# Attention over fp32 tokens on TensorE: split operands against 64x64 products, with the phases in another order

## The chip, the cores and the metric

One Trainium2 chip, 8 cores, each with its own share of the batch and no traffic between them. The metric is the device time of the slowest core, in microseconds (us). TensorE is PE in the tables (its weight loads are PEld), VectorE is DVE, ScalarE is ACT, GpSimd is POOL, SyncE is SP.

## The reference

A batch of 2048 samples, each with 39 tokens (13 numeric, 26 looked up in tables) of 64 numbers. Three attention layers of two heads, then a linear layer over all tokens and a sigmoid:

```python
def _interact(x, wq, wk, wv, wo, wres):
    Q = (x @ wq.T).reshape(b, f, H, D)
    K = (x @ wk.T).reshape(b, f, H, D)
    V = (x @ wv.T).reshape(b, f, H, D)
    scores = jnp.einsum('bqhd,bkhd->bhqk', Q, K) / jnp.sqrt(jnp.float32(D))
    attn = jax.nn.softmax(scores, axis=-1)
    out = jnp.einsum('bhqk,bkhd->bqhd', attn, V).reshape(b, f, e)
    return out @ wo.T + x @ wres.T
...
x = jnp.concatenate([num_emb, cat_emb], axis=1)
for l in range(L):
    x = _interact(x, W_Q[l], W_K[l], W_V[l], W_O[l], W_Res[l])
logits = x.reshape(x.shape[0], -1) @ W_final.T + b_final
return jax.nn.sigmoid(logits.squeeze(-1))
```

Here b = 2048, f = 39, e = 64, H = 2, D = 32, L = 3.

## The kernel before

A core has 256 samples. Six samples make a group: three (index j) lie side by side in the free dimension, 117 token columns, and two (index t) lie on the two halves of the 128 partitions, 64 numbers each. Two groups (index g) make a chunk; there are 22 chunks, the last with one group. The weights of queries and keys, and of values and output, are multiplied together once at the start, so that a layer of a chunk needs these products on PE, each function with its line in the rows:

- `project_keys` (L398, L399, L402): tokens times the key weights of each head, into `ps_key`.
- `score` (L430): tokens against keys for each of the six (g, j), into `ps_s`.
- `project_values` (L380, `ps_val`), and for the last layer `project_worth` (`ps_worth`), which folds the final linear layer in.
- `turn_probs` (L421): the probabilities transposed into `ps_t`.
- `skip_into` (L380, `ps_y`) and `mix_values` (L445, `ps_y`): the residual product, and on top of it probabilities times values.
- `turn` (L369 to L374): the next chunk's gathered tokens, transposed into `ps_x`.

Tokens and weights are split into a high and a low fp32r part (`x_hi` and `x_lo`, `key_hi` and `key_lo` and so on), and a projection is three products, high x high, low x high, high x low (`by_parts`), over all 128 partitions with weights that hold both t in a block-diagonal form. For the scores the tokens are kept a third time in fp32, spread out with zeros (`x_diag`), and a fourth time for the last layer (`x_end`). So ACT copies each layer's tokens out of PSUM four or five times (`take_x_high`, `take_x_halves`, `take_y_high`, `take_y_halves`, all L601) and DVE subtracts once for the low part (`low_part`, L787).

DVE does the softmax: `maxima` (L766) and `subtract` (L773) per group out of `ps_s`, `sums` (L748), `invert` (L753), `probabilities` (L759), and for the last layer `head_logits`, `head_means`, `add_heads` and `skip_logits`. ACT does the exponentials (L681) and `spread` (L673), which copies the turned probabilities three times into a masked block layout. POOL issues the gathers (three per step) and multiplies (`multiply_worth` L297, `multiply_skip` L287, the numeric tokens).

The order is written out by hand: one loop over steps, in which layer 0 works on chunk `this`, layer 1 on the chunk before (`past1`), layer 2 on `past2`, and the last sums on `past3` and `past4`. Each engine runs its own list of these phases; semaphores join them. There is one `ps_s`, so `score` of one layer waits for `subtract` of the layer ahead of it in PE's order (`scores_taken`).

## Time and profile before

| | us |
|---|---|
| median of 3 runs (271.49 to 272.19) | 271.89 |
| the profiled execution, its own time | 271.56 |
| span of its slowest core, first to last instruction | 269.7 |
| PE busy in that span | 249.4 (92%) |
| ACT busy | 225.1 (83%) |
| DVE busy | 220.1 (82%) |
| POOL busy | 135.8 (50%) |

The spans of the eight cores lie between 268.5 and 269.7 us. The profiled execution takes 1.9 us more than its span, for what lies around the instructions. Busy shares are means over a start (weights, indices, first gathers), a long regular middle and a drain; the middle is what the steps of the loop repeat.

### The profile page before, as it was taken

How to read it: one execution, taken by the hardware profiler on the slowest of the kernel's cores; microseconds unless marked ns; L12 is line 12 of the kernel's file. 1: busy time of each engine (PE TensorE's matmuls, PEld its weight loads, DVE VectorE, ACT ScalarE, POOL GpSimd, SP SyncE). 2: the span in 40 equal slices, each digit the busy share in tenths (PEclk: the TensorE clock that was granted, in tenths of full speed). 3: DMA queues.
4: the chain of work that ended last, by engine and by line, in shares of the span. 5: the costliest groups of instructions: out<-in, count | busy, mean ns of one | idle time of the engine just before them, and what ended most of it. 6: DMA issues, size and time to landing. Idle time of an engine off the chain costs nothing.

```text
span 269.7 us, 7158 instructions; the slowest of 8 cores (268.5 to 269.7 us)
## 1 busy us (share of the span) xinstructions
PE 249.4 (92%) x2657; PEld 233.6 (87%) x2657; DVE 220.1 (82%) x626; ACT 225.1 (83%) x556; POOL 135.8 (50%) x172
## 2 busy tenths in 40 slices
PE   3677999999999999999999999999999999999951
PEld 3566889999999999999999999999999999998841
DVE  6634477888998898898988988998899889898772
ACT  1224589999999999999999999999999999999850
POOL 6788712084473663743835736538447364112220
PEclk9999999999999999999999999999999999999995
DMA  3000100000000000000000000000000000000000
GB/s 72 15 13 17 22 5 6 4 8 6 14 8 8 14 5 10 11 7 11 8 8 14 5 10 12 6 10 9 9 14 8 6 14 0 4 0 4 0 2 0
DMA packets 3012, 2.71 MB, mean 10 GB/s; under 512 B 1850, under 2 KB 1992, under 8 KB 2978
## 3 DMA queue, kind: packets, MB, share of 16 engines
q0 software_dynamic: 2112, 1.77, 3.4%
q8 instruction: 22, 0.36, 0.5%
q10 hardware_dynamic: 249, 0.20, 0.5%
q1 hardware_dynamic: 617, 0.28, 0.4%
q14 instruction: 12, 0.10, 0.1%
HBM read 2.24 MB, written 0.00 MB: 8 GB/s over the span
## 4 chain that ended last, share of the span: by engine, by line
PE 83%; DVE 5%; ACT 4%; POOL 3%; issue 2%; DMA 1%; POOLq 0%; DVEq 0%
PE ps_s L430 20%; PE ps_y L445 15%; PE ps_val L380 10%; PE ps_t L421 8%; PE ps_y L380 6%; PE ps_key L398 6%; PE ps_key L402 5%; PE ps_key L399 5%; PE ps_worth L380 5%; ACT mix L673 2%; DMA key_in<-in_w_key 1%; DVE den L748 1%; ACT probs L681 1%; DVE probs L759 1%; POOL tok_main L237 1%
## 5 line engine op out<-in xcount | busy, mean ns | idle before, releaser
L297 POOL TENSOR_TENSOR gain<-probs,worth 78x468 f32<-78x468 f32 (+1 forms) x22 | 30.3, 1378 | 99.7 <-ACT worth L601 99.7
L430 PE MATMUL ps_s<-keys,x_diag 128*78 128x78 f32 x774 | 66.8, 236 | 2.3 <-issue 1.7
L673 ACT ACTIVATE mix<-ps_t,same 117x312 f32<-117x312 f32 (+1 forms) x132 | 60.4, 513 | 7.4 <-PE ps_t L421 5.8
L430 PEld LDWEIGHTS ps_s<-keys,x_diag 128*78 128x78 f32 x774 | 62.4, 153 | 3.5 <-issue 2.7
L766 DVE TENSOR_REDUCE top<-ps_s 78x6 f32<-78x234 f32 x129 | 45.5, 392 | 17.5 <-PE ps_s L430 16.3
L237 POOL DMA_INDIRECT tok_main<-in_tables,row_main x44 | 45.2, 1028 | 10.3 <-issue 8.4
L748 DVE TENSOR_REDUCE den<-probs 78x12 f32<-78x468 f32 (+1 forms) x66 | 41.0, 623 | 9.6 <-ACT probs L681 7.2
L681 ACT ACTIVATE probs<-probs 78x468 f32<-78x468 f32 (+1 forms) x66 | 38.4, 584 | 12.3 <-DVE probs L773 11.8
L445 PE MATMUL ps_y<-mix,vals 117*64 117x117 f32 x688 | 45.0, 272 | 1.2 <-ACT mix L673 1.0
L773 DVE TENSOR_TENSOR probs<-ps_s,top 78x234 f32<-78x234 f32 x129 | 45.0, 388 | 0.1
L398 PE MATMUL ps_key<-x_hi,key_hi 128*128 128x234 f32 (+1 forms) x132 | 42.0, 318 | 0.5 <-ACT x_hi L601 0.5
L445 PEld LDWEIGHTS ps_y<-mix,vals 117*64 117x64 f32 x688 | 35.2, 137 | 7.1 <-issue 1.9
L601 ACT ACTIVATE keys<-ps_key 128x468 f32<-128x468 f32 (+1 forms) x66 | 36.8, 557 | 2.0 <-issue 0.5
L402 PE MATMUL ps_key<-x_lo,key_hi 128*128 128x234 f32 (+1 forms) x132 | 36.9, 280 | 0.0
L399 PE MATMUL ps_key<-x_hi,key_lo 128*128 128x234 f32 (+1 forms) x132 | 36.9, 279 | 0.0
L601 ACT ACTIVATE x_diag<-ps_y 64x234 f32<-64x234 f32 (+1 forms) x88 | 31.7, 360 | 1.0 <-DVE x_lo L787 0.5
L759 DVE TENSOR_TENSOR probs<-probs,inv 78x468 f32<-78x468 f32 (+1 forms) x44 | 27.8, 632 | 0.8
L421 PE MATMUL ps_t<-ident,probs 78*117 78x78 f32 x172 | 25.9, 273 | 2.4 <-DVE probs L759 2.4
L421 PEld LDWEIGHTS ps_t<-ident,probs 78*117 78x117 f32 x172 | 21.5, 184 | 6.2 <-issue 4.5
L398 PEld LDWEIGHTS ps_key<-x_hi,key_hi 128*128 128x128 f32 x132 | 25.9, 196 | 0.7 <-issue 0.6
L402 PEld LDWEIGHTS ps_key<-x_lo,key_hi 128*128 128x128 f32 x132 | 25.9, 196 | 0.0
L380 PE MATMUL ps_val<-val_hi,x_hi 128*117 128x256 f32 x86 | 25.9, 301 | 0.0
(119 smaller groups left out, 517.7 us busy)
## 6 DMA issues: line engine op xcount, KB each, us to landing
tok_main<-in_tables,row_main POOLq DMA_INDIRECT x44
tok_rest<-in_tables,row_rest POOLq DMA_INDIRECT x22
key_in<-in_w_key ACTq DMA_DIRECT2D x1, 144.0 KB, 3.3
val_in<-in_w_val SPq DMA_DIRECT2D x1, 144.0 KB, 3.3
res_w<-in_wres_t SPq DMA_DIRECT2D x2, 32.0 KB, 2.7
num_in<-in_num ACTq DMA_DIRECT2D x1, 52.4 KB
fin_in<-in_w_fin SPq DMA_DIRECT2D x1, 41.8 KB
cat_sb<-in_cat SPq DMA_DIRECT2D x1, 27.1 KB
```

The source lines that it names most:

```text
L237: pool.indirect_dma_start(out=tok_main[:, c, t, :], out_offset=None, in_=tab_rows, in_offset=bass.IndirectOffsetOnAxis(ap=row_main[:, c, t ...
L380: last = nc.tensor.matmul(out, w_parts[w], x_parts[x], start=(k == 0), stop=(stop and k == 2), skip_group_check=True)
L398: nc.tensor.matmul(to, w_high, high, start=True, stop=False, skip_group_check=True)
L399: nc.tensor.matmul(to, w_low, high, start=False, stop=False, skip_group_check=True)
L402: last = nc.tensor.matmul(to, w_high, low, start=False, stop=True, skip_group_check=True)
L421: last = nc.tensor.transpose(ps_t[0:TOK, k:k + QROWS], probs[n][:, g, h, :, :].rearrange("p j k -> p (j k)"), ident[0:QROWS, 0:QROWS])
L430: last = nc.tensor.matmul(ps_s[0:QROWS, k:k + H * F], x_diag[n][:, g, j, :, :].rearrange("p t q -> p (t q)"), keys[n][:, g, j, :, :].rearr ...
L445: last = nc.tensor.matmul(ps_y[n][E * t:E * (t + 1), g * TOK:(g + 1) * TOK], vals[n][:, g, t, h, :], mix[n][:, g * H + h, :, t, :], start= ...
L601: return nc.scalar.activation(to, of, ACT.Copy)
L673: last = nc.scalar.activation(mix[n][:, 0:k, j, :, :].rearrange("p n t q -> p n (t q)"), mix_t[:, 0:k, 0:QROWS], ACT.Copy, scale=same[0:TO ...
L766: nc.vector.tensor_reduce(top[n][:, g].rearrange("p j h -> p (j h)"), ps_s[0:QROWS, g * J * H * F:(g + 1) * J * H * F].rearrange("p (r k) ...
L773: last = nc.vector.tensor_tensor(probs[n][:, g].rearrange("p h j k -> p j h k"), ps_s[0:QROWS, g * J * H * F:(g + 1) * J * H * F].rearrang ...
```

## The change

- Tokens stay in fp32, one copy a layer (`x[n]`, two buffers by the chunk's parity). `x_hi`, `x_lo`, `x_diag`, `x_end`, the split weights and `low_part` are gone. ACT copies each layer's tokens out of PSUM once (`take_x`, `take_y`).
- Each product works on one half of the partitions (one t) at a time, 64 rows by at most 64 columns of the array: keys and residual as two pieces (t), values, worth, scores and turned probabilities on all four combinations of row half and column half. The turned probabilities are now products with the identity (`matmul`, no longer `transpose`), split at 64 columns (`TILES`). `mix_values` keeps its 117 x 64 pieces, and `turn` its transposes.
- Scores lie on partitions 0 to 38 (group 0) and 64 to 102 (group 1), with t in two PSUM banks, so `maxima` and `subtract` are one instruction of 103 x 468 each instead of two of 78 x 234.
- PSUM: `ps_val` (two banks) serves values and worth, `ps_ty` (two banks) holds both the turned probabilities and the one `ps_y`, `ps_s` has two banks and stays a single buffer.
- The order of phases on PE, ACT and DVE is new, and POOL's gathers wait for a product of PE (`val_done`, `s_done`). On PE phases of equal piece shape stand together; the shape changes into `turn`, into and out of `mix_values` of layer 1, and into and out of `mix_values` of layer 0.
- The row numbers of the first gathers are placed by PE from the raw indices before DVE does its arithmetic on them, and the rest of the setup is rewritten to match.

```diff
-        x_hi = [sb(f"x_hi{n}", [P, G, TOK], F32R) for n in range(L)]
-        x_lo = [sb(f"x_lo{n}", [P, G, TOK], F32R) for n in range(L)]
-        x_diag = [sb(f"x_diag{n}", [P, G, J, T, F]) for n in range(L)]
-        x_end = sb("x_end", [P, G, J, F])
+        x = [sb(f"x{n}", [P, 2, G, TOK]) for n in range(L)]
...
-        ps_key, ps_s, ps_t = bank("ps_key"), bank("ps_s"), bank("ps_t")
-        ps_val, ps_worth = bank("ps_val"), bank("ps_worth")
-        ps_y = [bank(f"ps_y{n}") for n in range(L - 1)]
-        ps_x = bank("ps_x")
...
+        ps_ty = ctx.enter_context(nc.psum_tensor("ps_ty", [P, G, 512], F32))
+        ps_y = ps_ty[:, 1, :]
+        ps_s = ctx.enter_context(nc.psum_tensor("ps_s", [P, T, 512], F32))
+        ps_val = ctx.enter_context(nc.psum_tensor("ps_val", [P, T, 512], F32))
...
                 def project_keys(n, c):
 
-                    ng = groups_in(c)
-                    high, low = x_parts(n, ng)
-                    pe.wait_ge(hi_ready[n], c + 1)
                     for h in range(H):
-                        to = ps_key[:, h * G * TOK:h * G * TOK + even(ng)]
-                        w_high, w_low = flat(key_parts, n, h)
-                        nc.tensor.matmul(to, w_high, high, start=True, stop=False, skip_group_check=True)
-                        nc.tensor.matmul(to, w_low, high, start=False, stop=False, skip_group_check=True)
-                        if h == 0:
-                            pe.wait_ge(lo_ready[n], c + 1)
-                        last = nc.tensor.matmul(to, w_high, low, start=False, stop=True, skip_group_check=True)
+                        for t in range(T):
+                            half = slice(E * t, E * (t + 1))
+                            last = nc.tensor.matmul(ps_key[half, h * G * TOK:h * G * TOK + groups_in(c) * TOK],
+                                                    key_w[half, n, h, :], tokens_of(n, c)[half],
+                                                    start=True, stop=True, skip_group_check=True)
                     last.then_inc(key_done[n], 1)
 
                 def project_values(n, c):
+
                     for g in range(groups_in(c)):
-                        last = by_parts(ps_val[0:TOK, g * T * H * E:(g + 1) * T * H * E], (x_hi[n][:, g, :], x_lo[n][:, g, :]),
-                                        flat(val_parts, n))
+                        for t in range(T):
+                            half = slice(E * t, E * (t + 1))
+                            for first, end in TILES:
+                                last = nc.tensor.matmul(ps_val[first:end, t, g * H * E:(g + 1) * H * E], x[n][half, c % 2, g, first:end],
+                                                        val_w[half, n, :, :].rearrange("p h e -> p (h e)"),
+                                                        start=True, stop=True, skip_group_check=True)
                     last.then_inc(val_done[n], 1)
 
                 def project_worth(c):
-                    ng = groups_in(c)
+
                     for h in range(H):
-                        last = by_parts(ps_worth[0:QROWS, h * G * TOK:h * G * TOK + even(ng)], flat(out_parts, h), x_parts(last_l, ng))
+                        for g in range(groups_in(c)):
+                            for t in range(T):
+                                half = slice(E * t, E * (t + 1))
+                                last = nc.tensor.matmul(ps_val[HALF * g:HALF * g + F, t, h * TOK:(h + 1) * TOK], out_w[half, h, :],
+                                                        x[last_l][half, c % 2, g, :], start=True, stop=True, skip_group_check=True)
                     last.then_inc(val_done[last_l], 1)
 
                 def turn_probs(n, c):
-                    for g in range(groups_in(c)):
+
+                    for t in range(T):
                         for h in range(H):
-                            k = (g * H + h) * P
-                            last = nc.tensor.transpose(ps_t[0:TOK, k:k + QROWS], probs[n][:, g, h, :, :].rearrange("p j k -> p (j k)"),
-                                                       ident[0:QROWS, 0:QROWS])
+                            k = TURNED + (t * H + h) * F
+                            for g in range(groups_in(c)):
+                                rows = slice(HALF * g, HALF * g + F)
+                                for first, end in TILES:
+                                    last = nc.tensor.matmul(ps_ty[first:end, g, k:k + F],
+                                                            probs[n][0][rows, t, h, :, :].rearrange("p j k -> p (j k)")[:, first:end],
+                                                            ident[rows, rows], start=(g == 0), stop=True, skip_group_check=True)
                     last.then_inc(t_done[n], 1)
 
                 def score(n, c):
 
-                    for g in range(groups_in(c)):
-                        for j in range(J):
-                            k = (g * J + j) * H * F
-                            last = nc.tensor.matmul(ps_s[0:QROWS, k:k + H * F], x_diag[n][:, g, j, :, :].rearrange("p t q -> p (t q)"),
-                                                    keys[n][:, g, j, :, :].rearrange("p h k -> p (h k)"),
-                                                    start=True, stop=True, skip_group_check=True)
+                    for j in range(J):
+                        for g in range(groups_in(c)):
+                            for t in range(T):
+                                half = slice(E * t, E * (t + 1))
+                                to = ps_s[HALF * g:HALF * g + F, t, 0:H * TOK].rearrange("p (h j k) -> p h j k", h=H, j=J)
+                                last = nc.tensor.matmul(to[:, :, j, :],
+                                                        x[n][half, c % 2, g, j * F:(j + 1) * F],
+                                                        keys[n][half, g, j, :, :],
+                                                        start=True, stop=True, skip_group_check=True)
                     last.then_inc(s_done[n], 1)
 
                 def skip_into(n, c):
 
-                    ng = groups_in(c)
-                    by_parts(ps_y[n][:, 0:even(ng)], flat(res_parts, n), x_parts(n, ng), stop=False)
+                    for t in range(T):
+                        half = slice(E * t, E * (t + 1))
+                        last = nc.tensor.matmul(ps_y[half, 0:groups_in(c) * TOK], res_w[half, n, :], tokens_of(n, c)[half],
+                                                start=True, stop=False, skip_group_check=True)
+                    last.then_inc(r_done[n], 1)
...
+                def take_x(c):
...
+                    copy(x[0][:, c % 2, 0:ng].rearrange("p g (j f) -> p g j f", j=J),
+                         ps_x[:, token_cols(c)].rearrange("p (g f j) -> p g j f", g=G, j=J)[:, 0:ng]).then_inc(x_ready[0], 1)
...
+                def take_y(n, c):
...
+                    copy(tokens_of(n + 1, c), ps_y[:, 0:groups_in(c) * TOK]).then_inc(x_ready[n + 1], 1)
...
+                    nc.vector.tensor_reduce(top[n][0:rows].rearrange("p t h j -> p t (h j)"),
+                                            ps_s[0:rows, :, 0:J * H * F].rearrange("p t (r k) -> p t r k", k=F),
+                                            AX, ALU.max).then_inc(top_ready[n], 1)
...
+                    nc.vector.tensor_tensor(probs_of(n, c)[0:rows].rearrange("p t h j k -> p t (h j) k"),
+                                            ps_s[0:rows, :, 0:J * H * F].rearrange("p t (r k) -> p t r k", k=F),
+                                            top[n][0:rows].rearrange("p t h j -> p t (h j)").unsqueeze(3).to_broadcast([rows, T, H * J, F]),
+                                            ALU.subtract).then_inc(sub_ready[n], 1)
...
+                        pool.wait_ge(val_done[0], this + 1)
...
+                        pool.wait_ge(val_done[1], past1 + 1)
...
+                        pool.wait_ge(s_done[2], past2 + 1)
```

PE, at the seam between two steps in the middle of the program: `mix_values` of layer 0, then what stands there up to the next step's `score` of layer 0. Names are output <- moving, stationary; the last numbers are the output's size, in brackets the semaphores waited for. Before:

```order
L445 MATMUL ps_y<-mix,vals 64x117 [waits mix_ready0,val_ready0]
L445 MATMUL ps_y<-mix,vals 64x117 x7
L421 MATMUL ps_t<-ident,probs 117x78 [waits p_ready1,mix_ready0]
L421 MATMUL ps_t<-ident,probs 117x78 x3
L380 MATMUL ps_worth<-x_hi,out_hi 78x234 [waits val_ready2,parts_made]
L380 MATMUL ps_worth<-x_lo,out_hi 78x234
L380 MATMUL ps_worth<-x_hi,out_lo 78x234
L380 MATMUL ps_worth<-x_hi,out_hi 78x234
L380 MATMUL ps_worth<-x_lo,out_hi 78x234
L380 MATMUL ps_worth<-x_hi,out_lo 78x234
L430 MATMUL ps_s<-keys,x_diag 78x78 [waits sub_ready2,key_ready0,diag_ready0]
L430 MATMUL ps_s<-keys,x_diag 78x78 x5
```

and in the changed kernel, where `score` of layer 2 stands ahead of `mix_values`:

```order
L439 MATMUL ps_s<-keys,x 39x2x39 [waits sub_ready1,key_ready2,x_ready2]
L439 MATMUL ps_s<-keys,x 39x2x39 x11
L458 MATMUL ps_ty<-mix,vals 64x117 [waits mix_ready0,val_ready0]
L458 MATMUL ps_ty<-mix,vals 64x117 x7
L415 MATMUL ps_val<-x,out_w 39x117 [waits val_ready1,out_kept]
L415 MATMUL ps_val<-x,out_w 39x117 x7
L449 MATMUL ps_ty<-x,res_w 64x234 [waits x_ready1]
L449 MATMUL ps_ty<-x,res_w 64x234
L439 MATMUL ps_s<-keys,x 39x2x39 [waits sub_ready2,key_ready0,x_ready0]
L439 MATMUL ps_s<-keys,x 39x2x39 x11
L427 MATMUL ps_ty<-ident,probs 64x39 [waits r_done1,p_ready1,mix_ready0]
L427 MATMUL ps_ty<-ident,probs 53x39
```

The turned probabilities of layer 1 moved behind `score` of layer 0, as 16 products of 64 or 53 by 39 (the first two are shown) instead of four transposes; the residual of layer 1 moved here; `score` is 12 pieces instead of 6 and `worth` 8 instead of 6.

DVE, at the same seam. Before, from the sums of layer 1 to the maxima of layer 0:

```order
L748 TENSOR_REDUCE den<-probs 78x12 [waits exp_ready1]
L753 RECIPROCAL inv<-den 78x12 [waits den_ready1]
L759 TENSOR_TENSOR probs<-probs,inv 78x468 [waits inv_ready1]
L766 TENSOR_REDUCE top<-ps_s 78x6 [waits s_done2]
L766 TENSOR_REDUCE top<-ps_s 78x6
L773 TENSOR_TENSOR probs<-ps_s,top 78x3x2x39 [waits top_ready2] x2
L787 TENSOR_TENSOR x_lo<-ps_y,x_hi 128x234 [waits hi_ready1]
L753 RECIPROCAL inv<-den 78x12 [waits den_ready2]
L806 TENSOR_TENSOR part_h<-num_h,inv 78x12 [waits num_done,inv_ready2]
L793 TENSOR_REDUCE partial_skip<-skip 128x6 [waits skip_ready]
L766 TENSOR_REDUCE top<-ps_s 78x6 [waits s_done0]
L766 TENSOR_REDUCE top<-ps_s 78x6
```

and in the changed kernel, from the maxima of layer 2, the last of one step, into the next step:

```order
L751 TENSOR_REDUCE top<-ps_s 103x12 [waits s_done2]
L758 TENSOR_TENSOR probs_1<-ps_s,top 103x468 [waits top_ready2]
L751 TENSOR_REDUCE top<-ps_s 103x12 [waits s_done0]
L758 TENSOR_TENSOR probs<-ps_s,top 103x468 [waits top_ready0]
L772 TENSOR_REDUCE num_h<-gain 103x12 [waits gain_ready]
L779 TENSOR_TENSOR part_h<-num_h,inv 103x12 [waits num_done,inv_ready2]
L784 TENSOR_TENSOR partial<-part_h 103x2x3 [waits part_done]
L732 TENSOR_REDUCE den<-probs 103x12 [waits exp_ready0]
L738 RECIPROCAL inv<-den 103x12 [waits den_ready0]
L744 TENSOR_TENSOR probs<-probs,inv 103x468 [waits inv_ready0]
L751 TENSOR_REDUCE top<-ps_s 103x12 [waits s_done1]
L758 TENSOR_TENSOR probs<-ps_s,top 103x468 [waits top_ready1]
```

`x_lo` is gone, maxima and subtraction are one instruction each, and every chain of one layer (maximum, subtraction; sum, reciprocal, product) stands unbroken, so that most instructions follow the one whose result they read. `subtract` of layer 2 is the last of a step, and `score` of layer 0 in the next step waits for it (`sub_ready2` above).

## Rows read from the trace of the kernel before

**Rows 1.** The page: the span.
```profile
span 269.7 us, 7158 instructions; the slowest of 8 cores (268.5 to 269.7 us)
```

**Rows 2.** Stretch: us, busy PE, PEld, DVE, ACT, POOL, PEclk, DMA share, GB/s.
```profile
42.40:234.50 192.10, 192.10 (x2172) 181.80 (x2170) 171.71 (x483) 182.91 (x451) 100.75 (x118) 1.00 0.04 9
```

**Rows 3.** Timeline of PE: first transpose of chunks 0, 3 and 21.
```profile
14.39 0.40 PE L369 MATMUL ps_x<-ident,tok_main 104*128 104x104 f32 x1 [2.94 <-POOL tok_num L278]
...
42.36 0.25 PE L369 MATMUL ps_x<-ident,tok_main 104*128 104x104 f32 x1
...
234.47 0.26 PE L369 MATMUL ps_x<-ident,tok_main 104*128 104x104 f32 x1
```

**Rows 4.** The chain that ended last, about one step: start us, us, what.
```profile
131.07 0.84 PE ps_s L430 x12
131.91 0.15 PE ps_key L398
132.06 0.11 PE ps_key L399
...
132.62 0.95 PE ps_y L445 x16
133.57 0.56 PE ps_t L421 x4
134.14 0.66 PE ps_worth L380 x6
...
136.35 0.70 PE ps_val L380 x6
...
138.00 0.53 PE ps_y L380 x3
...
140.34 0.38 PE ps_t L421 x4
...
141.46 0.33 PE ps_y L380 x3
```

**Rows 5.** Timeline of PE in the setup: products of 32 rows, two row groups.
```profile
4.95 0.42 PE L459 MATMUL ps_t<-key_in 32*128 32x64 f32 x1
5.11 0.42 PE L459 MATMUL ps_key<-key_in 32*128 32x64 f32 x1
...
5.38 0.84 PE L459 MATMUL ps_t<-key_in 32*128 32x64 f32 x3
```

**Rows 6.** DVE's groups in 42.4 to 234.5 us: busy, mean ns, idle before.
```profile
L766 DVE TENSOR_REDUCE top<-ps_s 78x6 f32<-78x234 f32 x108 | 38.0, 392 | 12.8 <-PE ps_s L430 11.6
...
L748 DVE TENSOR_REDUCE den<-probs 78x12 f32<-78x468 f32 x54 | 34.2, 634 | 5.1 <-ACT probs L681 4.4
L759 DVE TENSOR_TENSOR probs<-probs,inv 78x468 f32<-78x468 f32 x36 | 22.9, 638 | 0.6
...
L793 DVE TENSOR_REDUCE partial_skip<-skip 128x6 f32<-128x234 f32 x18 | 6.9, 385 | 0.0
```

**Rows 7.** Timeline of DVE: a chain of layer 1 and what follows it.
```profile
131.38 0.64 DVE L748 TENSOR_REDUCE den<-probs 78x12 f32<-78x468 f32 x1 [0.27 <-ACT probs L681]
132.06 0.22 DVE L753 RECIPROCAL inv<-den 78x12 f32<-78x12 f32 x1
132.31 0.65 DVE L759 TENSOR_TENSOR probs<-probs,inv 78x468 f32<-78x468 f32 x1
132.88 0.70 DVE L766 TENSOR_REDUCE top<-ps_s 78x6 f32<-78x234 f32 x2
```

**Rows 8.** Timeline of ACT: a spread, and the pair of copies behind it.
```profile
134.17 1.34 ACT L673 ACTIVATE mix<-ps_t,same 117x312 f32<-117x312 f32 x3
135.40 0.73 ACT L601 ACTIVATE x_diag<-ps_y 64x234 f32<-64x234 f32 x2
```

**Rows 9.** ACT's exponentials in 42.4 to 234.5 us.
```profile
L681 ACT ACTIVATE probs<-probs 78x468 f32<-78x468 f32 x54 | 32.0, 593 | 5.4 <-DVE probs L773 5.0
```

525 lines of the change are left out of this document (233 added, 292 removed).

## Prediction

> **What bounds the kernel now.** I read the busy times by stretch first. Between 42.4 and 234.5 us PE is busy for all of the 192.1 us, DVE for 171.7, ACT for 182.9, POOL for 100.8, and PE's granted clock is full, the upper of its two levels, 2.4 GHz [rows 2]. The first transposes of chunks 3 and 21 stand at 42.36 and 234.47 [rows 3]: 18 steps in 192.1 us, 10.67 us a step. The reader should see that in this stretch PE never waits, so a step costs what PE's phases add up to, and the chain, which runs on PE alone there, lists them [rows 4]: keys 0.15 + 5 x 0.11 = 0.71 us for each of three layers, values 0.70 to 0.74 for two, worth 0.66, turned probabilities 0.56 and 0.38, scores 3 x 0.84, mixing 2 x 0.95, residual 0.53 and 0.33, and about 0.25 for the transposes. The sum is 2.13 + 1.42 + 0.66 + 0.94 + 2.52 + 1.90 + 0.86 + 0.25 = 10.68, the step. Outside the stretch there are 42 us ahead and 35 us behind, where the chunks start and drain and single chains count [rows 1, 3].
>
> **Prices on PE.** An fp32 product leaves two records. A score record moves 78 columns and they come 0.84 / 12 = 0.070 us apart, 0.90 ns a column [rows 4]. Mixing has 16 records of 117 columns in 0.95 us; at 0.90 ns each alone would take 0.105, together 1.7. So its two column halves run side by side: 8 pairs at 0.10 us, and 0.15 left over for entering another shape of pieces. Leaving it costs about the same: the four transposes behind mixing take 0.56 where they else take 0.38, the residual behind it 0.53 instead of 0.33 [rows 4]. One change of shape is thus 0.15 to 0.20, say 0.17. The four transposes move 78 columns, yet are 0.10 apart: the 117 weight columns set that pace, 0.82 ns a column, so 64 columns of weights need about 0.055 us. Two row groups also run side by side: in the setup one group's products come 0.22 us apart, with the other's between them, and 0.21 when alone [rows 5]. Row and column halves both at once, four abreast, no row shows. The Trainium skill has it (TensorEngine Tiling (Array Packing), Key Properties): tiles load weights and multiply independently, and changing the mode drains the array.
>
> **The change, PE.** With four abreast, per step: keys 3 layers x 4 records in each of two tiles x 0.20 (234 columns) = 2.40, worse than 2.13, since only two of the four tiles are in use; values 2 x 4 x 0.11 = 0.88; worth 4 x 0.10 = 0.40; turned probabilities, 32 records a layer of 39 columns, bound by the 64 weight columns, 2 x 8 x 0.055 = 0.88; scores, 24 records a layer, 3 x 6 x 0.07 = 1.26; mixing 1.60; residual 2 x 2 x 0.20 = 0.80; transposes 0.25; five changes of shape instead of four 0.85. Sum 9.3 us, 1.4 less than now. The bounds: lower than this no row lets it go; with two abreast only, values, worth, turned probabilities and scores double, +3.4, and the step is 12.7. I take four, as each of the two kinds keeps the full pace of one where it is shown.
>
> **The change, DVE.** The three `x_lo` go. What stays stands in chains. A sum of 468 is 634 ns and its reciprocal follows after 0.68; the product follows the reciprocal after 0.25, and what doesn't depend on a product follows it after 0.57, though it takes 0.64 [rows 6, 7]. One maximum of 468 isn't in the trace; two of 234 take 0.70 together and one sum of 468 takes 0.634 [rows 6, 7], and I take the sum's figure, for the subtraction too. Per step: three maxima 3 x 0.67, three subtractions 3 x 0.57, head sums 0.66, means and their addition 0.28 (from the row of the reciprocal), three sums 3 x 0.67, reciprocals 0.67, two products 1.14, skip sums 0.31. Sum 8.8 us. Now the loop: `subtract` of layer 2 is DVE's last work in a step, `score` of layer 0 waits for it, since `ps_s` is one buffer, and DVE's first work is the maximum of that score. So DVE stands still for the end of the subtraction (0.07) and a whole score: the wait and the exposed first weights 0.1, 0.42, about 0.2 until the last record lands (a record lasts some 0.25, well over its spacing [rows 3]). That is 9.6. Twice a sum must wait for an exponential of 593 ns that stands on ACT behind a spread [rows 8, 9]: I add 0.3, and have 9.9.
>
> **The change, ACT and the shared banks.** ACT is busy 182.9 / 18 = 10.2 us a step now; six half copies at 0.365 and the extra copy of the last layer go [rows 2, 8], which leaves about 7.6. It is off the bound, but in one chain that closes on itself: turned probabilities and `ps_y` share banks, so residual 1, turned 1, spread 1, mixing 1, copy, residual 0, turned 0, spread 0, mixing 0, copy follow each other once a step. With 0.2 behind each product phase until ACT sees it: 0.40 + 0.42 (a score stands between) + 0.65 + 1.35 (three spreads 0.41 apart [rows 8]) + 1.15 + 0.40, then 0.55 + 0.80 (keys stand between) + 0.65 + 1.85 (an exponential between the spreads) + 1.35 + 0.40 = 10.0. POOL does what it did in 5.6 of a step; its new waits for PE delay only gathers of chunks that are needed a step later, which costs nothing while its total stays under the step.
>
> So three circuits lie close together: PE 9.3, DVE 9.9, shared banks 10.0. Circuits so close disturb each other, since each engine has a fixed order. I take 10.1 us a step: 18 x (10.67 - 10.1) = 10.3 us less. Outside the stretch I take 3 us less: the indices take fewer dependent steps before the first gather (the first transpose stands at 14.39 [rows 3]), no weights are split, and in the drain each layer's tokens are one copy instead of a copy, a subtraction and two copies. Against the profiled execution's own 271.6: 271.6 - 10.3 - 3 = 258.3. The median shown is 0.3 above that execution, so 258 for it.
>
> **Rivals.**
>
> *Pieces too short to be started four abreast.* Records of 0.055 and 0.07 us four abreast must start every 14 to 17 ns; the densest stream shown is mixing, every 50 to 60 ns [rows 4]. Between two abreast (27 to 35 ns) and four I take three: values, worth, turned probabilities and scores cost 4/3, +1.1, PE 10.4, and as PE is then the longest of three close circuits, 10.6. That gives 271.6 - 1.3 - 3 = 267. The skill states a floor of this kind (TensorE: Matmul & The Clock Gate, "Wait — 56ns, not 53.3ns?"): about 25 ns from start to start however small the product; by it the 24 score records take 0.60 and the 32 turned ones 0.80, +1.3 a step, an estimate from that page of about 269. Whether it holds across tiles no row shows. For this rival speaks that no denser stream exists in the trace; against it that in mixing both halves keep the full pace of one. Chance 0.18.
>
> *Only two abreast*, the other side: row and column halves don't add up. Then 12.7 a step, 271.6 + 18 x 2.07 - 3 = 306, slower. It decides when more than a third of the 3.4 us that four abreast saves is lost. Against it: the two kinds run side by side each by itself [rows 4, 5]. Chance 0.07.
>
> *The shared banks are the bound*, with another half to one microsecond in them because a spread or a copy queues behind an exponential or a key copy on ACT: 10.6 to 11.2, 267 to 278, about half of it slower than now. For it speaks that the circuit is already the longest. Chance 0.11.
>
> *PE's clock falls* to the lower level, 1.2 GHz, since PE, which now is always busy at the upper level [rows 2], would wait in every step. PE's 9.3 would double to 18.6 and the run take over 350. No row of the stretch shows such a fall; chance 0.03.
>
> **How the numbers follow.** The forecast has 0.61, with a step of 9.6 to 10.4 and 2 to 4 us outside: 248 to 264. The range reaches to the pieces started three abreast and half of the shared-bank case: 248 to 270. Measurement tells about 0.3% from no change, here 0.8 us. Faster: 0.61, with 0.14 of the first rival and 0.05 of the third, 0.80; same: 0.02 of each of these two, 0.04; slower: 0.07 and 0.03 of the second and fourth, and what is left of the others, 0.02 and 0.04, 0.16.
>
> **What would show each step.** Score records of a layer within 0.42 us, 32 turned records within 0.45, keys 0.80 a layer; if scores take 0.6 or more the first rival holds, with 0.84 the second. A DVE with little idle time, its waits at the maximum of layer 0; ACT under 8 us a step; transposes of successive chunks 10.1 apart; PE with some idle time for the first time. I am wrong above all if four tiles don't keep the pace of one, or if the waits across three engines cost more than 0.2 us over the longest circuit.

## The result and the profile after

The changed kernel takes 283.26 us (median of 4 runs, 282.81 to 284.56) against 271.9 for the kernel before in the same session: ratio 1.0427, interval 1.039 to 1.0464. It is 4.3% slower; the prediction said 258, with 270 as its upper end.

The page of the profiled execution, on its slowest core: busy times, and the shares of the chain that ended last.

```profile
span 281.4 us, 12465 instructions; the slowest of 8 cores (276.4 to 281.4 us)
...
PE 230.1 (82%) x5457; PEld 179.9 (64%) x5457; DVE 214.6 (76%) x432; ACT 179.8 (64%) x398; POOL 133.1 (47%) x166
...
DVE 60%; PE 24%; ACT 6%; issue 4%; DMA 1%; POOL 0%; DVEq 0%; ACTq 0%
```

PE has stopped being the bound: the chain that ended last now runs on DVE for 60% of the span. The first transposes of chunks 0, 3 and 21, as in [rows 3], on the timeline of PE:

```profile
12.33 0.41 PE L380 MATMUL ps_x<-ident,tok_main 104*128 104x104 f32 x1 [1.60 <-DMA tok_rest<-in_tables,row_rest]
...
38.20 0.31 PE L380 MATMUL ps_x<-ident,tok_main 104*128 104x104 f32 x1
...
233.87 0.31 PE L380 MATMUL ps_x<-ident,tok_main 104*128 104x104 f32 x1
```

From these, against [rows 1, 3], the 11.7 us of the span fall into four places. Up to chunk 3 it is 4.2 us faster (38.20 against 42.36; the other half of the cores reaches chunk 3 at 39.8 to 40.5, only 2 us faster). From chunk 3 to 21 it takes 195.7 us instead of 192.1, 10.87 a step instead of 10.67, 3.6 us slower; forecast was 10.1. From the transpose of chunk 21 to the issue of the result's first store it takes 39.4 instead of 32.6, 6.8 us slower. From there to the end it takes 8.1 instead of 2.7, 5.4 us slower (4.1 to 4.5 us on the seven other cores). So the slowest core of this profile lost most at its end; cores that reach chunk 3 late come out within 1 to 3 us of it, with less gained at the start and less lost at the end.

The stretch that answers to [rows 2], and two of the drain; columns as there:

```profile
38.20:233.87 195.67, 175.57 (x4512) 137.19 (x4510) 169.85 (x317) 147.43 (x325) 103.64 (x122) 1.00 0.05 10
...
258.00:264.00 6.00, 2.76 (x35) 1.96 (x32) 3.81 (x10) 2.27 (x6) 0.95 (x2) 0.67 0.00 0
264.00:270.00 6.00, 1.89 (x22) 1.41 (x20) 3.96 (x8) 1.51 (x3) 1.76 (x2) 0.50 0.01 3
```

In the stretch PE, DVE and ACT are all idle for part of the time, and the clock stays at its upper level; it falls only where PE has little left to do, in the drain.

PE's new phases on the timeline: start, then the time until the last record's modelled end.

```profile
159.44 0.62 PE L439 MATMUL ps_s<-keys,x 64*39 64x78 f32 x24
...
166.79 0.62 PE L439 MATMUL ps_s<-keys,x 64*39 64x78 f32 x24 [0.80 <-DVE probs L758]
167.20 0.64 PE L427 MATMUL ps_ty<-ident,probs 39*64 39x39 f32 x32
167.62 0.65 PE L404 MATMUL ps_val<-val_w,x 64*53 64x128 f32 x15
```

24 score records give way to the 32 turned ones after 0.41 us, these to the values after 0.42: 17 and 13 ns a record on average, the pace of four abreast. DVE's groups between 38.2 and 233.9 us, to be set beside [rows 6]: busy, mean ns of one, idle before.

```profile
L744 DVE TENSOR_TENSOR probs<-probs,inv 103x468 f32<-103x468 f32 x36 | 39.0, 1084 | 1.2
L758 DVE TENSOR_TENSOR probs<-ps_s,top 103x468 f32<-103x468 f32 x54 | 34.8, 645 | 1.9
L751 DVE TENSOR_REDUCE top<-ps_s 103x12 f32<-103x468 f32 x54 | 34.4, 637 | 15.5 <-PE ps_s L439 15.5
L732 DVE TENSOR_REDUCE den<-probs 103x12 f32<-103x468 f32 x53 | 33.3, 629 | 3.4 <-ACT probs L681 3.4
...
L784 DVE TENSOR_TENSOR partial<-part_h 103x6 f32<-103x6 f32 x16 | 6.4, 401 | 0.5
```

Maxima, sums and subtractions cost what was forecast. The product `probs*inv` takes 1084 ns instead of 638 [rows 6], and the addition of the heads 401, where the kernel before takes 151. Over 468 columns the subtraction, of the same kind and length, takes 645. What differs is that product and addition read both inputs from SBUF, while the subtraction reads one from PSUM. One step, DVE first and then POOL, both timelines:

```profile
158.76 0.37 DVE L784 TENSOR_TENSOR partial<-part_h 103x6 f32<-103x6 f32 x1
...
159.97 0.65 DVE L744 TENSOR_TENSOR probs<-probs,inv 103x468 f32<-103x468 f32 x1
...
163.89 1.52 DVE L744 TENSOR_TENSOR probs<-probs,inv 103x468 f32<-103x468 f32 x1
```
```profile
158.69 0.41 POOL L278 TENSOR_TENSOR tok_mul<-num_in 78x128 f32<-78x128 f32 x1
...
160.00 1.12 POOL L297 TENSOR_TENSOR skip<-x,skip_w 128x234 f32<-128x234 f32 x1 [0.38 <-ACT x L633]
...
163.70 1.20 POOL L307 TENSOR_TENSOR gain<-probs,worth 103x468 f32<-103x468 f32 x1
```

Where DVE starts first (159.97 against 160.00) its product takes 0.65 and POOL's `skip` 1.12, where 0.64 is its length alone. Where POOL starts first (163.70 against 163.89) the product takes 1.52: it ends 0.51 behind `gain`, as `skip` ended 0.50 behind its product, so each waits for the other's end but for some 0.14 of its own length. The same holds for 250 of the 253 overlaps of a product and a POOL multiplication on the eight cores between 42 and 220 us: the second ends 0.49 to 0.52 behind the first. Sums, those of the heads too, which read one input from SBUF, keep 0.62 to 0.64 in all their 350 overlaps. The addition at 158.76 waits for `tok_mul` of 158.69 in the same way. Nothing of this shows as idle time: the waiting instruction counts as busy.

### The profile page after: what moved, and what is told of

Read it like the earlier page. It is cut to its first block, busy times and chain, and to the rows that moved or that the text cites. A ratio compares the mean times of both kernels' runs of the same rounds, so it can differ in the third digit from the quotient of the medians.

```text
span 281.4 us, 12465 instructions; the slowest of 8 cores (276.4 to 281.4 us)
## 1 busy us (share of the span) xinstructions
PE 230.1 (82%) x5457; PEld 179.9 (64%) x5457; DVE 214.6 (76%) x432; ACT 179.8 (64%) x398; POOL 133.1 (47%) x166
## 4 chain that ended last, share of the span: by engine, by line
DVE 60%; PE 24%; ACT 6%; issue 4%; DMA 1%; POOL 0%; DVEq 0%; ACTq 0%
DVE probs L744 14%; DVE probs L758 12%; DVE top L751 11%; DVE den L732 10%; PE ps_s L439 7%; PE ps_ty L458 5%; DVE inv L738 4%; PE ps_key L393 4%; DVE num_h L772 3%; ACT mix L672 3%; DVE partial L784 3%; PE ps_ty L449 2%; ACT probs L681 2%; PE ps_ty L427 2%; DVE partial_skip L766 1%
## 5 line engine op out<-in xcount | busy, mean ns | idle before, releaser
L672 ACT ACTIVATE mix<-ps_ty,same 117x312 f32<-117x312 f32 (+1 forms) x132 | 60.6, 514 | 17.0 <-PE ps_ty L427 17.0
L393 PE MATMUL ps_key<-x,key_w 64*64 64x234 f32 (+1 forms) x528 | 66.2, 364 | 0.9 <-ACT x L633 0.9
L751 DVE TENSOR_REDUCE top<-ps_s 103x12 f32<-103x468 f32 (+1 forms) x66 | 42.0, 637 | 31.9 <-PE ps_s L439 31.9
L439 PE MATMUL ps_s<-keys,x 64*39 64x78 f32 x1548 | 48.5, 236 | 14.6 <-DVE probs L758 12.2
L458 PE MATMUL ps_ty<-mix,vals 117*64 117x117 f32 x688 | 45.6, 272 | 14.3 <-ACT mix L672 14.1
L681 ACT ACTIVATE probs<-probs 103x468 f32<-103x468 f32 (+1 forms) x66 | 39.1, 592 | 15.1 <-DVE probs L758 15.1
L732 DVE TENSOR_REDUCE den<-probs 103x12 f32<-103x468 f32 x66 | 41.5, 629 | 5.6 <-ACT probs L681 5.6
L744 DVE TENSOR_TENSOR probs<-probs,inv 103x468 f32<-103x468 f32 (+1 forms) x44 | 44.2, 1006 | 1.5
L393 PEld LDWEIGHTS ps_key<-x,key_w 64*64 64x64 f32 x528 | 40.1, 137 | 7.6 <-issue 1.5
L758 DVE TENSOR_TENSOR probs<-ps_s,top 103x468 f32<-103x468 f32 (+1 forms) x66 | 42.5, 645 | 2.3
## 6 DMA issues: line engine op xcount, KB each, us to landing
fin_in<-in_w_fin SPq DMA_DIRECT2D x1, 41.8 KB
```

The lines of the kernel that those rows point to most:

```text
L393: last = nc.tensor.matmul(ps_key[half, h * G * TOK:h * G * TOK + groups_in(c) * TOK], key_w[half, n, h, :], tokens_of(n, c)[half], start=T ...
L439: last = nc.tensor.matmul(to[:, :, j, :], x[n][half, c % 2, g, j * F:(j + 1) * F], keys[n][half, g, j, :, :], start=True, stop=True, skip_ ...
L458: last = nc.tensor.matmul(ps_y[E * t:E * (t + 1), g * TOK:(g + 1) * TOK], vals[n][:, t, g, h, :], mix[n][:, t * H + h, :, g, :], start=Fal ...
L672: last = nc.scalar.activation(mix[n][:, :, j, 0:groups_in(c), :].rearrange("p n g q -> p g n q"), ps_ty[0:TOK, 0:groups_in(c), TURNED:TURN ...
L681: nc.scalar.activation(probs_of(n, c)[0:rows], probs_of(n, c)[0:rows], ACT.Exp, scale=SCALE).then_inc(exp_ready[n], 1)
L732: nc.vector.tensor_reduce(den[n][0:rows].rearrange("p t h j -> p (t h j)"), probs_of(n, c)[0:rows].rearrange("p t h j k -> p (t h j) k"), ...
```

## The experiments

Edits are shown condensed to the calls that move; the conditions around them are left out.

**Does the collision set the step?** The changed kernel with POOL's multiplications moved to where DVE has no operation with two inputs in SBUF:

```diff
-gather_next(i, 0); multiply_numbers(ahead2); add_bias(ahead2)
-multiply_skip(past2)
-pool.wait_ge(val_done[1], past1 + 1); gather_next(i, 1)
-multiply_worth(past3)
+multiply_numbers(ahead2); add_bias(ahead2); gather_next(i, 0)
+pool.wait_ge(p_ready[0], this + 1)
+multiply_skip(past2); multiply_worth(past3)
+pool.wait_ge(val_done[1], past1 + 1); gather_next(i, 1)
```

> The changed kernel, with POOL's multiplications moved: the numbers ahead of the first gather, skip and gain behind probabilities of layer 0. Theory: a DVE operation with two inputs in SBUF and a POOL multiplication can't run together, and the one that starts second waits; this makes two products of 0.65 us 1.14 and the addition of the heads 0.42 instead of 0.15, 1.27 us a step on the longest circuit. Then the products come back to 0.65 to 0.7, the addition to 0.16, steps are 9.6 to 9.9 us instead of 10.98, and the median is 261 (258 to 264). Rival 1, the products are long by their own shape (103 partitions, a turned layout): they stay at 1.14 and the time at 282 to 284. Rival 2, another circuit (shared banks, PE's waits) sets the step and DVE's length has slack: products of 0.65, but steps of 10.6 or more and a median over 276.

275.23 us, ratio 1.0128 (1.0101 to 1.0155). DVE's groups on core 4, 45 to 215 us, and the transposes of chunks 3 to 21 on cores 0 and 4 (count, ns min/median/max, first and last start):

```profile
L746 DVE TENSOR_TENSOR probs<-probs,inv 103x468 f32<-103x468 f32 x34 | 22.0, 646 | 1.2
L786 DVE TENSOR_TENSOR partial<-part_h 103x6 f32<-103x6 f32 x16 | 2.7, 168 | 0.6
```
```profile
L382 PE MATMUL ps_x<-ident,tok_main x19: 307/308/310, 41.6 to 228.3; 104*128 104x104 f32 x19
```
```profile
L382 PE MATMUL ps_x<-ident,tok_main x19: 307/308/311, 38.2 to 218.8; 104*128 104x104 f32 x19
```

Product and addition are about as in the kernel before. On core 4 the step is (218.8 - 38.2) / 18 = 10.03 us, on cores 5 to 7 10.05 to 10.13, 0.8 less than before the edit and about the 10.1 of the prediction; on cores 0 to 3 it is 10.4, for another reason (below). (The expectations write 10.98 for the changed kernel's step; its transposes give 10.87.) The median missed the expected 261: cores 0 to 3 end some 9 us after the others, and even the better half does not step in the expected 9.6 to 9.9. The same with POOL's two products nearly gone (their inputs are cut likewise):

```diff
-    skip[:, 0:ng].rearrange("p g j f -> p (g j) f"),
+    skip[:, 0:ng, :, 0:1].rearrange("p g j f -> p (g j) f"),
...
-    gain[0:rows].rearrange("p t h j k -> p (t h j k)"),
+    gain[0:rows].rearrange("p t h j k -> p (t h j) k")[:, :, 0:1],
```

> The changed kernel, with POOL's skip and gain multiplications cut to one of 39 columns (this part of the computation is left out; all else, the multiplication of the numbers too, stays). Theory of the collision: products 0.65 to 0.75 us, addition still 0.4, steps 9.9 to 10.1, median 265 (262 to 268). Rival 1, long by their own shape: products 1.14, no change. Rival 2, another circuit: products 0.65 to 0.75, steps over 10.6, median over 275.

269.09 us, ratio 0.9867 (0.9809 to 0.9924), 1 us above the expected range. Products 656 ns, additions still 407 (core 4), steps 10.04 to 10.06 us on all eight cores, with every gather in the changed kernel's place. A longer product by its own shape is ruled out by both runs. That the step stays at 10.05 whether the addition takes 168 or 407 says that this part of DVE's chain doesn't set it then. The reverse, in the kernel before: `skip` issued ahead of the second gather.

> The kernel before, with POOL's skip multiplication moved ahead of the second gather, so that it starts when DVE's product of layer 1 is about to start; nothing else differs. Theory of the collision: where skip starts first, this product takes up to 1.15 us instead of 0.645, and where the product starts first, skip takes up to 1.2 us instead of 0.64. DVE has about 1 us of slack a step there, so the median moves by 0 to 9 us (272 to 281). Rival 1, the length comes from the shape of the changed kernel's product: all products stay at 0.65, skip at 0.64, the median within 0.8 us of 271.9.

272.91 us, ratio 1.0039 (1.0025 to 1.0054). DVE and POOL on core 1:

```profile
132.95 0.78 DVE L759 TENSOR_TENSOR probs<-probs,inv 78x468 f32<-78x468 f32 x1
...
139.65 0.63 DVE L759 TENSOR_TENSOR probs<-probs,inv 78x468 f32<-78x468 f32 x1
```
```profile
132.59 0.64 POOL L287 TENSOR_TENSOR skip<-x_end,skip_w 128x234 f32<-128x234 f32 x1
...
139.82 1.47 POOL L297 TENSOR_TENSOR gain<-probs,worth 78x468 f32<-78x468 f32 x1 [3.95 <-ACT worth L601]
```

The old kernel's product stretches too as soon as POOL is ahead of it, here by most of what was left of `skip`: 0.71 to 0.80 us in all 128 such overlaps, short of the 1.15 that was given as the most. Where it is ahead, `gain` is the one that stretches (1.47 for 1.14 alone; so it does in the unedited kernel, below). So it is the order of starting, not the new layout.

**The end of the run.** One store instead of two strided ones of 8-byte pieces; the host puts the rows in order.

```diff
-for g in range(G):
-    sp.dma_start(out[...].rearrange("(s j) t -> s j t", j=J)[g:...:G], y[0:n * J, g, :])
+sp.dma_start(out, y[:].rearrange("p g t -> p (g t)"))
```

> The changed kernel, with its result stored by one transfer in the order in which it lies on the chip, instead of two strided ones of 8-byte pieces; nothing else differs. If the two strided stores are what makes the end long (8.1 us from the first issue to the end of the span, where the kernel before needs 2.65), that falls to 2.5 to 3.0 us and the median from 283.3 to about 277.8 (277 to 278.5). If the end is long for another reason, such as what the cores do when they finish, at most 1 us is gained. Steps stay 10.98 us in either case.

280.44 us, ratio 1.0326 (1.0306 to 1.0346), 2.8 less than the changed kernel. On core 0 the store goes out at 275.59 and the span ends at 278.0, 2.4 us; the eight cores take 1.7 to 2.4. The 8.1 us of the profiled core were not the rule, so half of what was expected came. The reverse, two stores in the kernel before:

> The kernel before with its result stored in two transfers of 8-byte pieces, as the changed kernel does; nothing else differs. Theory: this end takes 4.1 to 4.5 us from the first issue instead of 2.3 to 2.7, and the median rises by 1.6 to 2.5 us to 273.5 to 274.4. Rival: the second store lies beside the first; then at most 0.5 us more.

274.26 us, ratio 1.0066 (0.9999 to 1.0133): 2 us more, but with an interval that reaches 1. From the first issue to the end the cores take 3.3 to 3.8 us instead of 2.3 to 2.7, about 1 us more and not the 4.1 to 4.5 that were expected. The second store goes out 0.37 us behind the first here, 0.99 behind it in the changed kernel.

The rest of the drain: in the changed kernel the two groups of a chunk stand on partitions (39 and 103 rows of 468), in the kernel before they follow each other along the row (78 rows of 234 or 468). The last chunk has one group only. DVE there, after and then before:

```profile
266.32 0.64 DVE L758 TENSOR_TENSOR probs<-ps_s,top 39x468 f32<-39x468 f32 x1
...
268.00 1.00 DVE L784 TENSOR_TENSOR partial<-part_h 103x6 f32<-103x6 f32 x1 [0.22 <-DVE part_h L779]
268.92 0.62 DVE L732 TENSOR_REDUCE den<-probs 39x12 f32<-39x468 f32 x1
```
```profile
261.86 0.40 DVE L773 TENSOR_TENSOR probs<-ps_s,top 78x234 f32<-78x234 f32 x1
...
262.77 0.39 DVE L748 TENSOR_REDUCE den<-probs 78x6 f32<-78x234 f32 x1
```

A half chunk no longer takes half the time, in the one place where nearly every operation is on the path. So the kernel before, with a full last chunk:

```diff
 def groups_in(c):
-    return min(G, GROUPS - c * G)
+    return G
```

> The kernel before, with the last chunk computed in full (its second group is padding) and nothing else changed: this measures what a half last chunk saves there, since in the changed kernel the two groups stand on partitions and a half chunk's operations on DVE and ACT take as long as a whole one's (0.64 instead of 0.39 us). Theory: this is the larger part of the 6 us by which the drain grew before the store; then the drain here grows by 3 to 5 us, median 275 to 277. Rival: those operations lie beside others and the drain's growth has another cause (clock, order): at most 1 us more, 272 to 273.

279.02 us, ratio 1.0248 (1.0217 to 1.0279): 6.9 us more, over the 3 to 5 expected. Steps are unchanged (10.67); the way from the last transpose to the store, 32.6 before, is 38.7 to 40.6 on the eight cores, and 39.4 in the changed kernel. Its two ends differ by PE's clock. Core 0 takes 38.7, core 2 40.6; from 260 to 265 and 265 to 270 us (columns as in [rows 2]), core 0 first:

```profile
260.00:265.00 5.00, 3.19 (x37) 2.80 (x38) 1.72 (x4) 2.99 (x8) 1.73 (x2) 1.00 0.00 0
265.00:270.00 5.00, 0.77 (x8) 0.55 (x7) 3.63 (x13) 1.04 (x2) 1.13 (x1) 0.82 0.00 0
```
```profile
260.00:265.00 5.00, 3.43 (x22) 2.85 (x22) 1.79 (x5) 3.09 (x9) 1.62 (x2) 0.57 0.00 0
265.00:270.00 5.00, 3.02 (x18) 2.71 (x18) 2.77 (x10) 1.25 (x3) 0.44 (x2) 0.50 0.00 0
```

So in the kernel before the half chunk is worth 6.1 us with the clock at its upper level, and the earlier fall of the clock goes with another 1.9. That the changed kernel lost its 6.8 to the same cause is argued from this, not shown: in its drain the clock falls early too, and its chain there has other pieces that grew, the addition behind `gain` (1.00 instead of 0.17) and three phases of PE for a half chunk at the lower clock:

```profile
261.56 1.06 PE ps_ty L458 x8
...
263.06 1.05 PE ps_key L393 x8
...
264.61 1.02 PE ps_s L439 x12
```

No run separates these shares.

**The other half of the cores.** Both edits together:

> The changed kernel with both edits of the runs before: POOL's skip and gain behind probabilities of layer 0, the numbers ahead of the first gather, and one store. If the two savings add up: 275.2 less 2 to 3, 272.5 us (271.5 to 273.5), steps 10.4 us on cores 0 to 3 and 10.05 to 10.1 on cores 4 to 7 as in the run with the order alone. If they overlap (the store was hidden behind the slowest core), 275.

273.6 us, ratio 1.0056 (1.003 to 1.0081). They add up, with 1.6 us from the store, but now cores 4 to 7 step in 10.4 us and cores 0 to 3 in 10.07 to 10.12. The copy behind mixing of layer 1 in the run with the order alone, ACT's timeline on core 0 and on core 4 (the bracket: idle before, and for what):

```profile
136.53 0.37 ACT L635 ACTIVATE x<-ps_ty 128x234 f32<-128x234 f32 x1 [0.70 <-PE ps_ty L460]
```
```profile
140.10 0.37 ACT L635 ACTIVATE x<-ps_ty 128x234 f32<-128x234 f32 x1 [0.28 <-PE ps_ty L460]
```

Relative to the transpose of their step the mixing records lie alike on both cores, on average to 0.01 us; ACT's copy starts 0.4 us later on core 0, in every step: a late hand-over from PE. POOL runs a gather at that time on both. The changed kernel itself shows no such half: 10.86 to 10.91 us a step on all cores. The first gather moved behind `gain`:

> As order_store, but POOL's first gather stands behind gain too. On cores 0 to 3 of the run with the order alone, the copy that follows mixing of layer 1 starts 0.7 us after the last product of mixing is issued, elsewhere 0.3, and that is all by which their steps (10.4) are longer than those of cores 4 to 7 (10.05); the first gather runs on POOL just then. Theory: the gather on POOL is what delays this hand-over; then the copy starts after 0.3 on all cores, steps are 10.05 everywhere and the median is 266 (264 to 268). Rival: it has nothing to do with the gather; then 0.7 stays on cores 0 to 3, steps of 10.4, 272 to 273.

287.12 us, ratio 1.0513 (1.0478 to 1.0548). The good half steps in 10.04 to 10.09, the other in 10.9 to 11.1: the three gathers now follow one another, and on those cores what ACT and DVE do behind scores, mixing and worth starts up to 2 us late. The expected 266 us didn't come: this place is worse, so the place matters. Gathers left out behind the fourth chunk:

```diff
-                    if 1 <= m < PAIRS:
+                    if 1 <= m < 2:
...
-tok_main[:, c].rearrange("p t e -> p (t e)")
+tok_main[:, c % 4].rearrange("p t e -> p (t e)")
...
-tok_rest[:, m].rearrange("p t e -> p (t e)")
+tok_rest[:, m % 2].rearrange("p t e -> p (t e)")
```

> As order_store (POOL's multiplications moved, one store), but only the first four chunks are gathered; later chunks take these tokens again (this part of the computation is left out). In order_store half of the cores step in 10.4 us, the others in 10.05 to 10.1. Theory: gathers on POOL are what delays PE's hand-overs there: all cores at 10.05 or below, median 263 to 265. Rival: the delay has nothing to do with gathers: half of the cores stay at 10.4, median 272 to 273.

266.32 us, ratio 0.9791 (0.9765 to 0.9817), cores 0 and 4:

```profile
L379 PE MATMUL ps_x<-ident,tok_main x19: 307/308/310, 41.6 to 222.6; 104*128 104x104 f32 x19
```
```profile
L379 PE MATMUL ps_x<-ident,tok_main x19: 307/309/310, 38.1 to 219.4; 104*128 104x104 f32 x19
```

10.06 and 10.07, and 10.05 to 10.08 on the other six: without gathers the late hand-overs are gone. The run leaves out the instructions on POOL and their transfers together, so it doesn't tell which of the two delays. The first gather back ahead of the numbers, all gathers done:

```diff
-multiply_numbers(ahead2); add_bias(ahead2); gather_next(i, 0)
+gather_next(i, 0); multiply_numbers(ahead2); add_bias(ahead2)
```

> The changed kernel with one store and with POOL's skip and gain behind probabilities of layer 0, but the first gather left ahead of the numbers, where the change had it. The gather then lies where no core of the earlier runs showed late hand-overs from PE, and the numbers meet the addition of the heads again (0.4 instead of 0.16 us). Theory: late hand-overs on one half of the cores depend on where the gathers lie; here all cores step in 10.05 to 10.15 and the median is 265 (263.5 to 267), faster than the kernel before. Rival: they come wherever products no longer wait; then half of the cores stay at 10.4 or more and the median at 272 or above.

266.28 us, ratio 0.9795 (0.977 to 0.9821), steps of 10.04 to 10.08 on all cores: 2% faster than the kernel before. The same kernel again, on the same chip:

> The same kernel as order_gather_first once more, on another chip: if the time belongs to the kernel and not to that chip, 266 us (265 to 267.5) and steps of 10.05 to 10.1 on all cores. Rival: another chip has late hand-overs on one half of its cores here too; then 272 or more.

266.22 us, ratio 0.9798 (0.9779 to 0.9816). On that chip, in the same session, the other order again:

> The same kernel as order_store once more, on the chip of these runs: if late hand-overs come with this order of gathers on every chip, half of the cores step in 10.4 us and the median is 272 to 274; if they belonged to the chips it ran on, all cores step in 10.05 to 10.1 and the median is 264 to 266.

272.84 us, ratio 1.0046 (1.0024 to 1.0067), 10.36 to 10.41 on cores 0 to 3, 10.06 to 10.12 on the others. On three chips, then, the late half comes with this order (`pool_order`, `order_store`, `order_store_again`); which half it is changes with the chip. It is each time the half that also reaches chunk 3 some 3 us after the other (41.1 to 41.8 us against 37.5 to 38.4). A third run of the version with the gather first, on another chip:

> The kernel of order_gather_first a third time, since gather_first_again fell on the same chip as the first: if the time belongs to the kernel, 266 us (265 to 267.5), steps of 10.05 to 10.1 on all cores and 1.5 to 2.5% under the kernel before. Rival: on another chip hand-overs from PE are late on one half of the cores; then 271 or more.

265.82 us, ratio 0.979 (0.9764 to 0.9817), 10.05 to 10.08 on all cores. The numbers moved behind `gain`, which takes the second gather later:

> As order_gather_first, with the multiplication and addition of the numbers behind gain, where no operation of DVE with two inputs in SBUF runs. Theory: the addition of the heads falls from 0.4 to 0.16 us; DVE is no longer alone the bound at 10.05, so the step falls by 0 to 0.25 us and the median is 262 to 266.5. Rival: the numbers, gain and the second gather now follow each other, the gather lies later, and hand-overs from PE are late on half of the cores: 270 or more.

287.24 us, ratio 1.0545 (1.0514 to 1.0573). The addition is at 168 ns and the good half still steps in 10.05, so its length costs nothing there; the other half steps in 11.1 to 11.3, as the rival had it.

**What sets 10.05?** The exponentials of layer 1 behind all spreads of layer 0 (on top of gathers_last), and ahead of them (on top of order_gather_first; then also on numbers_late):

```diff
-spread(0, this, (0,)); exponentials(1, past1); spread(0, this, range(1, J))
+spread(0, this); exponentials(1, past1)      # spread_whole
+exponentials(1, past1); spread(0, this)      # exp_ahead, numbers_late_exp
```

> As gathers_last, with the exponentials of layer 1 behind all three spreads of layer 0 on ACT, not between them. Theory: once the products no longer wait, the circuit of the shared banks sets the step (residual, turned, spread, mixing, copy, twice), and the exponential in it costs its 0.48 us: steps of 9.6 to 9.75, median 259 to 261 if gathers_last gives 266. Rival: DVE's chain sets the step, and its sum of layer 1 waits longer for the later exponential: steps of 10.05 to 10.4, no gain or a loss of up to 5 us against gathers_last.

> As order_gather_first, with the exponentials of layer 1 ahead of all three spreads of layer 0 on ACT. The opposite move (behind all three) made the step 0.8 us longer. Theory: that the step of 10.05 is set by the chain that goes through DVE's sum and product of layer 1; then this saves 0.2 to 0.4 us a step, median 4 to 7 us below order_gather_first. Rival: the shared banks set it; the spreads end where they ended, and the time is the same within 1 us.

> As numbers_late, with the exponentials of layer 1 ahead of the spreads of layer 0 as in exp_ahead, which stepped in 9.97 us. Both savings together: steps of 9.7 to 9.95 us and a median of 260 to 265.5; by the rival of numbers_late 270 or more.

Behind: 289.84 us, ratio 1.0653 (1.0609 to 1.0697), and 10.9 even on the better half, so the later exponential costs 0.8 us a step. The saving that the theory of the shared banks promised did not come; whether those banks set 10.05 before the move, the run doesn't tell. Ahead: 265.87 us, ratio 0.9771 (0.9747 to 0.9794), steps of 9.95 to 10.03, a gain of 0.1 and not 0.2 to 0.4; on numbers_late 9.92 on the good half (286.86 us in all, the other half at 11.1 to 11.2). Neither theory of `exp_ahead` fits in size. That near 10 us several circuits stand so close that giving one more room uncovers the next would explain it, but no run shows it.

The changed kernel on another chip:

> The changed kernel once more on another chip. In its first profile the end took 8.1 us from the issue of the stores on one core and 4.1 to 4.5 on the other seven, and one half of the cores reached the fourth chunk 2 to 3 us later than the other. If both belong to the kernel: median 283 (281.5 to 284.5), the stores 4.1 to 4.5 us on most cores, one half of the cores 2 to 3 us later at the fourth chunk. Rival: the late half belonged to that chip; then all cores reach it at 37.5 to 38.5 us and the median is 280 to 281.5.

283.31 us, ratio 1.04 (1.0346 to 1.0455). Cores 4 to 7 reach chunk 3 at 40.0 to 40.4 us, the others at 37.4 to 38.3; the stores take 4.1 to 4.4 us. So the median and the half that starts late belong to the kernel and not to one chip; the half is the other one here.

## Why the prediction was wrong

The step that failed is "POOL does what it did in 5.6 of a step; its new waits for PE delay only gathers of chunks that are needed a step later, which costs nothing while its total stays under the step", and with it the term "two products 1.14" of DVE's sum. Moving POOL's multiplications among DVE's products costs: 2 x (1084 - 645) ns for the products and 401 - 151 ns for the addition, 1.1 us of DVE's chain, and the step loses 0.8. Without these collisions the step is 10.03 to 10.13 where gathers don't disturb it, and 10.1 was forecast. A second step failed by nearly as much, 11.0 us of the sum below: "Outside the stretch I take 3 us less".

The rows that could have told stood in the trace of before, and I passed over them: `gain` takes 1.46 us there where DVE's product has started 0.18 us ahead of it, as in each step of the stretch, and 1.14 in the drain, where no product runs. POOL's timeline:

```profile
138.99 1.46 POOL L297 TENSOR_TENSOR gain<-probs,worth 78x468 f32<-78x468 f32 x1 [3.91 <-ACT worth L601]
...
253.70 1.14 POOL L297 TENSOR_TENSOR gain<-probs,worth 78x468 f32<-78x468 f32 x1 [6.52 <-ACT worth L601]
```

The Trainium skill states the rule (SBUF — State Buffer, Who interferes with whom): a VectorE instruction with both inputs in SBUF and a GpSimd instruction that reads SBUF share a port, and whoever starts first holds it for its whole instruction. The trace agrees but for 0.14 us of overlap, with 1.12 and 1.52 us; the subtraction with one input in PSUM keeps 645 ns. By this rule the two products had to be bounded by 1.14 us from below and, each behind a whole `skip` or `gain`, by 1.14 + 0.64 + 1.18 = 2.96 from above; my range had no such end.

Point by point:

- *PE, four abreast, 9.3 a step:* the pace was right (24 scores 0.41, 32 turned 0.42), and PE is no longer the bound. The keys came as priced: four rounds of two records, 0.198 us apart, 0.79 a layer. The rivals "three abreast" and "two abreast" fall. The floor of about 25 ns from start to start that the Trainium skill states (TensorE: Matmul & The Clock Gate, "Wait — 56ns, not 53.3ns?") does not hold across four tiles: 13 to 17 ns here on average.
- *DVE, 9.9 a step:* maxima, sums and subtractions came as priced; the exposed score nearly (1.47 us from the start of the last subtraction to that of the next maximum, where 0.57 + 0.79 were forecast). The products and the addition were mis-sized, as above.
- *Shared banks, 10.0, and the step of 10.1:* the number came once the collisions were out, 10.05 with POOL cut away and the addition still long. That is partly luck, since no run shows which circuit sets it. ACT is busy 8.2 us a step, not 7.6.
- *The clock:* it stays at its upper level in the stretch, as taken; in the drain it falls sooner (0.67 in 258 to 264). This share isn't separated in the changed kernel; in `before_full` an early fall goes with 1.9 us.
- *"Outside the stretch I take 3 us less":* the start gained 2 to 4 us as forecast; the drain cost 12.2. I counted what goes there (copies, subtractions) and not what a half chunk costs in the new layout, 6 us by `before_full`, nor an early fall of the clock. The two stores I passed over: about 2 us on most cores, on one core in the profile 5.4.

Added up against the 258.3: 18 x (10.87 - 10.1) = 13.9 for the steps and 12.2 + 3 - 4.2 = 11.0 outside, 283.2; the profiled execution took 283.35. With the products' collisions out, the gathers in place and one store the same phases take 266 us, 6 less than the kernel before.

Three things are open. Why gathers make one half of the cores go on late behind PE, and why it is another half on another chip, no run shows; that gathers do it, and that their place decides, is shown. Which circuit sets 10.05 is not settled by the two moves of the exponential. And the 6.8 us of the drain ahead of the store aren't divided between the half chunk, the clock and the late addition.

## What to carry to other kernels

When a change moves work between two engines' programs, list for each operation on DVE with two inputs in SBUF what POOL does at that moment, and let one semaphore put POOL's multiplications where DVE reads PSUM or reduces: this alone took the kernel from 283.3 to 275.2 us. Durations in a trace hold for the neighbours that they had there. Price the last, partial tile by the new layout, and the output's stores, since in the drain little hides either.

## What the hardware showed that I had not expected

- A DVE product of 0.65 us and a POOL product of 0.64 or 1.18 us take turns, by order of starting, but for 0.14 us; the one that waits counts as busy (1.52 and 1.12 us). An addition of 6 columns took 1.00 us behind `gain`.
- Score records four abreast come 17 ns apart on average (four every 0.07 us), turned ones 13.
- Gathers delay by 0.4 to 2 us what ACT and DVE start behind PE's products, on one half of the cores only (cores 0 to 3 on some chips, 4 to 7 on others): 10.4 to 11.3 us a step against 10.05 in the same program.
- Two stores of 8-byte pieces take 3.3 to 4.6 us from the first issue to the end, once 8.1; one store of 16-byte rows 1.7 to 2.7 on most cores, 4.0 at the most.
